# A two-layer transformer on one core: the orders of SyncE, VectorE and GpSimd rewritten, with scratch buffers, the normalization and the last stages moved

## The chip, the cores and the metric

One core of a Trainium2 chip runs the whole program. The metric is device microseconds from start to end of one execution; less is better. The kernel before took 1511.68 us as the median of three runs (1510.90 to 1514.97).

## The reference, cut to what matters

`x` has 4 batches of 512 tokens of 512 features, in fp32. Two layers are applied, each an attention and a dense part, both on a layer norm of the running sum:

```python
x = x + L0_attn(_layernorm(x), qkvw, qkvb, ow, ob)      # 32 heads of 16, no mask
x = x + L0_ffn(_layernorm(x), q_scales, q_vals, bias)   # one dequantized 512x512 matrix
x = x + L1_attn(_layernorm(x), wq, wk, wv, wo)          # 32 heads of 16, rotary, causal
x = x + L1_ffn(_layernorm(x), k0, s0, k1, s1, k2, s2)   # three 512x512 sign matrices, relu between
```

## The kernel before, in words

**Steps.** The attention of both layers is cut into 256 steps: 2 layers x 4 batches x 8 "quads" of 4 heads x 4 key blocks of 128 tokens. Steps 0 to 127 are layer 0, steps 128 to 255 layer 1. In layer 1 key block k sees only queries from k*128 on, so its tiles have 512, 384, 256 and 128 columns.

**Slots.** Every engine walks through the same numbered slots, in order, with a function `slot(s)` of its own (SyncE L401, GpSimd L563, VectorE L697, ScalarE L784, TensorE L925). No engine reorders anything: what stands behind a waiting instruction waits too. In slot s TensorE makes step s (`shifted_tile`, L828, four tiles of transposed scores with the row maximum taken off), the raw scores of step s+6 from which VectorE takes row maxima (`score_pair`, L813; `pair_max`, L597), the weighted sum of step s-1 (`weigh`, L840), in every fourth slot a transpose of the maxima (`max_transpose`, L858), and then one dense unit, if the plan has one (`dense`, L868). Each unit is about a quarter of a stage's one matrix product:

- a PRE stage normalizes a batch (units T0 to T3, 128 tokens each, transposed by TensorE) and makes its queries, keys and values (Q, K, V, four each): 16 units;
- a POST stage of layer 0 makes the output projection (O0 to O3), the next norm (T) and the dense part (F): 12 units;
- a POST stage of layer 1 has O, T, eight hidden units H and four last units Y: 20 units.

`STAGES` gives each stage its first slot. The first stage begins at slot -14 (`FIRST`), so its last two units lie in slots 0 and 1. Layer 1's PRE stages begin at 96, 128, 160 and 176, its POST stages at 194, 214, 234 and 261; 256 to 260 have no unit.

**The data's way.** Q and K units are split in a high and a low part (`stage_hi`, `stage_lo`), stored to DRAM by SyncE (`store_parts`, L358, 3 stores a unit), and read back in the layout of the attention (`load_rows`, L316, four transfers a quad, two slots ahead of the first scores that read them). The row maxima go from PSUM through `max_rows` into `q_rows` (`place_max`, L331, in slots with s%4 == 2, for the step two slots on). A quad's output goes to DRAM (`store_attended`, L338), its row sums come back spread over partitions (`spread_sums`, L347), VectorE inverts them, `store_recs` (L352) stores them. An O unit of a POST stage loads attended values and inverses into `tmp` (`load_attended`, L303); GpSimd multiplies them (`attended`, L489), ScalarE makes the high part, GpSimd the low one (`attended_low`, L503). In layer 1 GpSimd also zeroes the masked triangle of each step (`mask`, L555), and TensorE's `weigh` waits for that.

**What shares what.** All DMAs are issued by SyncE, one after the other. `tmp` has six tiles: 0 and 1 for normalized rows, rotary and hidden units; 2 and 3 for attended values and, in layer 1, for VectorE's rotary products (L657, L658), for which `load_attended` waits on `qk_low`; 4 and 5 for inverses. Weights come in 36 pieces through `raw`; GpSimd splits them (`piece`, L518) in the slot that `PIECES` names, and SyncE loads each two slots before (`load_piece`, L374). For the sign matrices it waits, ahead of every piece, for all pieces before it:

```python
wait(sp, pieces, i if name in ("ffn", "sign") or i and PIECES[i - 1][0] in ("ffn", "sign") else i - 1)
```

GpSimd's order in a slot, before:

```python
reciprocal_root(now T); max_split; low_of_evacuated(done)
attended(soon O); add_bias(soon O); add_bias(now T)
piece(s); mask(s); attended_low(soon O)
```

"done", "now", "soon" are the units of slots s-1, s and s+1. VectorE, before: `evacuate(done)`, `pair_max(…, 0)`, `normalize(now T)`, reciprocal, `pair_max(…, 1)`, `statistics(soon T)`.

## Time and profile before

| what | value |
|---|---|
| median of three runs | 1511.68 us |
| the profiled execution | 1503.1 us, its span 1501.4 us |
| TensorE matmul busy | 1242.4 us (83%) |
| VectorE busy | 916.4 us (61%) |
| ScalarE busy | 656.2 us (44%) |
| GpSimd busy | 483.0 us (32%) |
| mean granted TensorE clock | 0.899 of 2.4 GHz |
| DMA queue of SyncE | 174.57 MB, 42.2% of 16 engines |

The span runs from the first to the last instruction; 1.7 us of the execution lie around it. Busy shares are means over stretches with different limits, so the rows below are taken by stretch. A row of a window gives its bounds and length in us, then the busy us (and number) of TensorE's matmuls, of its weight loads, of VectorE, ScalarE and GpSimd, then the granted TensorE clock as a share of 2.4 GHz, the share of the 16 DMA engines and GB/s. Slot s of the text is found in the trace by the first of its four `st` matmuls (L837): slot 0 begins at 71.1 us, slot 128 at 713.9, slot 255 ends at 1423.4.

### The profile page before, as it was taken

How to read it: one execution, taken by the hardware profiler on the slowest of the kernel's cores; microseconds unless marked ns; L12 is line 12 of the kernel's file. 1: busy time of each engine (PE TensorE's matmuls, PEld its weight loads, DVE VectorE, ACT ScalarE, POOL GpSimd, SP SyncE). 2: the span in 40 equal slices, each digit the busy share in tenths (PEclk: the TensorE clock that was granted, in tenths of full speed). 3: DMA queues.
4: the chain of work that ended last, by engine and by line, in shares of the span. 5: the costliest groups of instructions: out<-in, count | busy, mean ns of one | idle time of the engine just before them, and what ended most of it. 6: DMA issues, size and time to landing. Idle time of an engine off the chain costs nothing.

```text
span 1501.4 us, 19795 instructions
## 1 busy us (share of the span) xinstructions
PE 1242.4 (83%) x6720; PEld 690.0 (46%) x6720; DVE 916.4 (61%) x1356; ACT 656.2 (44%) x1357; POOL 483.0 (32%) x766
## 2 busy tenths in 40 slices
PE   4789889999899889889795788988767978978847
PEld 3435424544455435444452444545434544544435
DVE  4565677567755686567764567776627647647313
ACT  3155566555654464345432343443324424434401
POOL 1032400061106731251323625332244343343332
PEclk9889999999999999899897887979868988988968
DMA  5546534643465454533354334544533252242120
GB/s 158 161 137 202 145 93 115 194 113 101 115 192 150 108 135 115 155 100 101 89 151 139 93 96 114 155 122 114 149 100 78 60 149 59 73 128 59 45 92 28
DMA packets 141684, 175.84 MB, mean 117 GB/s; under 512 B 31224, under 2 KB 65656, under 8 KB 141584
## 3 DMA queue, kind: packets, MB, share of 16 engines
q1 hardware_dynamic: 141584, 174.57, 42.2%
q8 instruction: 55, 0.90, 0.3%
q14 instruction: 45, 0.37, 0.1%
HBM read 96.87 MB, written 76.55 MB: 116 GB/s over the span
## 4 chain that ended last, share of the span: by engine, by line
PE 50%; DVE 14%; DMA 13%; issue 7%; SPq 6%; POOL 6%; ACT 4%; POOLq 0%; DVEq 0%; ACTq 0%
PE o L854 8%; PE d L75 7%; PE st L837 7%; PE d L76 6%; PE d L77 6%; PE s L824 5%; DVE row_max L609 5%; DMA tmp<-recs_dram 4%; DMA out<-xa 2%; DMA qk_parts<-stage_hi 2%; PE d L915 2%; PE s L864 2%; ACT probs L744 2%; PE d L916 2%; DVE tmp L630 2%
## 5 line engine op out<-in xcount | busy, mean ns | idle before, releaser
L744 ACT ACTIVATE probs<-st 128x512 f32<-128x512 f32 (+3 forms) x1024 | 476.9, 515 | 428.8 <-PE st L837 424.1
L609 DVE TENSOR_REDUCE row_max<-s 128x2 f32<-128x1024 f32 (+3 forms) x512 | 518.6, 1020 | 53.9 <-PE s L824 44.8
L837 PE MATMUL st<-q_rows,k_rows 50*128 50x512 f32 (+3 forms) x1024 | 313.3, 417 | 51.3 <-ACT probs L744 30.5
L824 PE MATMUL s<-k_rows,q_rows 48*128 48x512 f32 (+3 forms) x1024 | 291.5, 454 | 35.1 <-DMA k_rows<-qk_parts 26.8
L854 PE MATMUL o<-probs,v_all 128*17 128x512 f32 (+3 forms) x2048 | 244.2, 551 | 52.6 <-POOL probs L560 52.5
L824 PEld LDWEIGHTS s<-k_rows,q_rows 48*128 48x128 f32 x1024 | 126.1, 196 | 230.5 <-issue 170.1
L837 PEld LDWEIGHTS st<-q_rows,k_rows 50*128 50x128 f32 x1024 | 147.7, 199 | 159.6 <-issue 69.4
L75 PE MATMUL d<-w_hi,xT_hi 128*128 128x512 f32 x296 | 135.5, 458 | 18.4 <-issue 18.2
L607 DVE TENSOR_TENSOR s<-s,const 128x256 f32<-128x256 f32 x256 | 108.3, 423 | 45.3 <-PE s L824 44.9
L76 PE MATMUL d<-w_lo,xT_hi 128*128 128x512 f32 x296 | 126.1, 426 | 0.0
L77 PE MATMUL d<-w_hi,xT_lo 128*128 128x512 f32 x296 | 124.8, 422 | 0.0
L75 PE MATMUL d<-xT_hi,w_hi 128*128 128x512 f32 x240 | 104.7, 436 | 4.2 <-DVE tmp L654 2.7
L679 DVE TENSOR_TENSOR xa<-d,xa 128x512 f32<-128x512 f32 x45 | 31.1, 692 | 125.4 <-PE d L77 125.4
L76 PE MATMUL d<-xT_lo,w_hi 128*128 128x512 f32 x240 | 97.9, 408 | 0.0
L77 PE MATMUL d<-xT_hi,w_lo 128*128 128x512 f32 x240 | 97.3, 406 | 0.0
L854 PEld LDWEIGHTS o<-probs,v_all 128*17 128x17 f32 x2048 | 34.8, 97 | 135.1 <-issue 79.2
L471 POOL TENSOR_TENSOR max_parts<-row_max,zeros 128x16 fp32r<-128x16 f32 x64 | 14.3, 223 | 248.0 <-DVE row_max L609 247.9
L559 POOL TENSOR_TENSOR gate<-zeros 128x1 f32<-128x1 f32 x128 | 25.3, 198 | 204.0 <-ACT probs L744 203.2
L493 POOL TENSOR_TENSOR tmp<-tmp 128x512 f32<-128x512 f32 x32 | 40.9, 1278 | 140.3 <-DMA tmp<-recs_dram 140.3
L75 PEld LDWEIGHTS d<-w_hi,xT_hi 128*128 128x128 f32 x296 | 62.9, 212 | 46.3 <-issue 32.8
L560 POOL TENSOR_SCALAR_AFFINE_SELECT probs<-probs 128x512 f32<-128x512 f32 x128 | 81.7, 638 | 0.0
L776 ACT ACTIVATE xT_hi<-tmp 128x512 fp32r<-128x512 f32 x32 | 20.2, 631 | 135.9 <-POOL tmp L493 83.6
(137 smaller groups left out, 1548.5 us busy)
## 6 DMA issues: line engine op xcount, KB each, us to landing
qk_parts<-stage_hi SPq DMA_DIRECT2D x128, 256.0 KB
q_rows<-qk_parts SPq DMA_DIRECT2D x128, 192.0 KB, 3.6
k_rows<-qk_parts SPq DMA_DIRECT2D x128, 192.0 KB, 4.5
qk_parts<-stage_lo SPq DMA_DIRECT2D x64, 256.0 KB
att_dram<-o_rows SPq DMA_DIRECT2D x64, 256.0 KB, 2.8
xa<-in_L_attn_x SPq DMA_DIRECT2D x32, 256.0 KB, 4.3
tmp<-att_dram SPq DMA_DIRECT2D x32, 256.0 KB
tmp<-recs_dram SPq DMA_DIRECT2D x32, 256.0 KB
```

The lines of the kernel that those rows point to most:

```text
L75: pe.matmul(out, lhs_hi, rhs_hi, start=first, stop=False)
L76: pe.matmul(out, lhs_hi, rhs_lo, start=False, stop=False)
L77: return pe.matmul(out, lhs_lo, rhs_hi, start=False, stop=last)
L493: step = pool.tensor_tensor(vals, vals, tmp[:, 4 + m % 2, :], ALU.mult)
L560: pool.affine_select(diagonal, diagonal, [[0, QH], [1, P]], ALU.is_ge, 0.0, base=0, channel_multiplier=-1).then_inc(masked, 1)
L607: dve.tensor_tensor(diagonal, diagonal, masked_by, ALU.add).then_inc(mask_added, 1)
L609: dve.reduce_max(row_max[:, v % 2, qt, first:first + 2], s_banks[:, 2 * i:2 * i + 2, 0:n], AX_X)\
L679: dve.tensor_tensor(xa[:, u.n, :], src[:, :], xa[:, u.n, :], ALU.add).then_inc(bank_free, 1)
L744: act.activation(probs[:, i % 2, h, q0:T], st_bank[h % 2][:, q0:T], ACT.Exp, scale=SCALE)\
L824: mm = pe.matmul(s_banks[:, bank, 0:n], q_rows[at:at + QK_ROWS, v % 3, pair, qt * P:(qt + 1) * P], k_rows[at:at + QK_ROWS, v % 3, pair, 0: ...
L837: pe.matmul(st_bank[h % 2][:, q0:T], k_rows[at:at + MAX_ROWS, v % 3, h // 2, k * P:(k + 1) * P], q_rows[at:at + MAX_ROWS, v % 3, h // 2, q ...
L854: mm = pe.matmul(o_bank[32 * h:32 * h + HD + 1, q0:T], v_all[:, gb % 3, k, 8 * g + QH * quad + h, :], probs[:, i % 2, h, q0:T], start=k == ...
```

## The change

- **Plan.** The first stage begins at slot -16. Layer 1's PRE stages of batches 2 and 3 begin at 162 and 180 (160 and 176 before), its POST stages at 198, 219, 242 and 263 (194, 214, 234 and 261). POST1 puts T0 between O2 and O3. The pieces of `wo` and of the signs move 2 and 4 slots back.
- **SyncE.** In a slot come first `load_attended` (3 slots ahead for O0 and O1, 2 for O2 and O3; 2 before) and `load_rows`, then `load_x` (5 ahead for T, 2 or 1 for O; 3 before), `spread_sums`, `store_parts` (in layer 1 three slots after the unit; one before), `store_x`, `load_piece`, `store_recs`, `store_attended`, `place_max`. Twelve transfers of -1.0 rows become two.
- **Buffers.** VectorE's rotary products go to `stage_lo`, read as fp32, not to `tmp` 2 and 3; so its evacuation of an odd Q or K waits until earlier parts are stored, and `load_attended` no longer waits for `qk_low`. `stats` and `mean_var` have four tiles (two before).
- **Normalization.** `normalize` moves from VectorE to GpSimd, a slot earlier.
- **VectorE.** Statistics come 3 slots (PRE) or 2 slots (POST) ahead; the last two rotary instructions (`combine`) come behind the slot's maxima.
- **GpSimd.** New order, below. **ScalarE** makes the rotary's high parts a slot later.

```diff
-FIRST = -14
+FIRST = -16
-POST1 = ([("O", n) for n in range(4)] + [("T", n) for n in range(4)] + [("H", n) for n in range(8)]
-         + [("Y", n) for n in range(4)])
+POST1 = ([("O", 0), ("O", 1), ("O", 2), ("T", 0), ("O", 3), ("T", 1), ("T", 2), ("T", 3)]
+         + [("H", n) for n in range(8)] + [("Y", n) for n in range(4)])
-    (PRE1, 1, 2, 0, 160), (PRE1, 1, 3, 0, 176),
-    (POST1, 1, 0, 1, 194), (POST1, 1, 1, 1, 214), (POST1, 1, 2, 1, 234),
-    (POST1, 1, 3, 1, STEPS + 5),
+    (PRE1, 1, 2, 0, 162), (PRE1, 1, 3, 0, 180),
+    (POST1, 1, 0, 1, 198), (POST1, 1, 1, 1, 219), (POST1, 1, 2, 1, 242),
+    (POST1, 1, 3, 1, STEPS + 7),
...
+W0_AT = {FIRST + 2: 0, FIRST + 4: 1, FIRST + 6: 2}
+ROWS_AT = {FIRST + 6: 0, FIRST + 8: 1, -3: 2}
...
-          + [("sign", n, k, 193 + KT * n + k) for n in range(3) for k in range(KT)])
+          + [("sign", n, k, 197 + KT * n + k) for n in range(3) for k in range(KT)])
...
                     wait(sp, at_low, m - 1)
-                    wait(sp, qk_low, pairs_until(u.stage))
...
+                    done, turned_at = AT.get(s - 1), AT.get(s - 3)
+                    for u in (AT.get(s + 2), AT.get(s + 3)):
+                        if u and u.kind == "O" and u.slot - s == (3 if u.n < 2 else 2):
+                            load_attended(u)
+                    if s > 0 and s % QT == 0 and s // QT + 2 < QUADS:
+                        load_rows(s // QT + 2)
+                    for u in (AT.get(s + 5), AT.get(s + 2), AT.get(s + 1)):
+                        if u and u.slot - s == x_ahead(u):
+                            load_x(u)
...
+                    if s % QT == 1 and QT < s <= STEPS + 1:
+                        spread_sums(s // QT - 1)
+                    if done and done.kind in "QK" and done.layer == 0:
                         store_parts(done)
+                    if turned_at and turned_at.kind in "QK" and turned_at.layer == 1:
+                        store_parts(turned_at)
+                    if s in ROWS_AT:
+                        load_rows(ROWS_AT[s])
                     if done and done.kind in ("F", "Y"):
                         store_x(done)
+                    if s + 2 in PIECE_AT:
+                        load_piece(PIECE_AT[s + 2])
+                    if s % QT == 3 and 2 * QT - 1 <= s <= STEPS + 3:
+                        store_recs(s // QT - 1)
                     if s % QT == 0 and 0 < s <= STEPS:
                         store_attended(s // QT - 1)
...
@@ gpsimd @@
+                def normalize(u):
+                    t = order_of("T", u.idx)
+                    pool.wait_ge(rstd_done, t + 1)
+                    if u.n >= 2:
+                        pool.wait_ge(unit_done, FIND[u.stage, "T", u.n - 2] + 1)
+                    else:
+                        wait(pool, qk_low, pairs_until(u.stage))
+                        wait(pool, hid_low, hidden_until(u.stage))
+                        wait(pool, unit_done, max([v.idx for v in UNITS[:u.idx] if v.kind == "T"], default=-1) + 1)
+                    pool.tensor_scalar(tmp[:, u.n % 2, :], xa[:, u.n, :], mean_var[:, t % QT, 0:1], rstd[:, t % 2, 0:1],
+                                       ALU.subtract, ALU.mult).then_inc(xn_done, 1)
...
                     if s % QT == 2 and 0 <= s + 2 < STEPS:
                         max_split((s + 2) // QT)
-                    if done:
-                        low_of_evacuated(done)
+                    if done and done.kind == "H":
+                        low_of_hidden(done)
+                    if soon and soon.kind == "T":
+                        reciprocal_root(soon)
+                        normalize(soon)
                     if soon and soon.kind == "O":
                         attended(soon)
...
+                    if pair:
+                        low_of_turned(twice, 0)
+                    if STEPS // 2 <= s < STEPS:
+                        mask(s)
+                    if pair:
+                        low_of_turned(twice, 1)
+                    if soon and soon.kind == "O":
+                        attended_low(soon)
+                    if now and now.kind == "O" and now.layer == 0:
+                        pool.wait_ge(x_in[now.n], 16 * (now.stage + 1))
+                        add_bias(now, 0, ob_added)
                     if now and now.kind == "T" and now.layer == 0 and STAGES[now.stage][3]:
                         pool.wait_ge(xn_done, order_of("T", now.idx) + 1)
                         add_bias(now, 1, fb_added)
                     if s in PIECE_AT:
                         piece(PIECE_AT[s])
-                    if STEPS // 2 <= s < STEPS:
-                        mask(s)
-                    if soon and soon.kind == "O":
-                        attended_low(soon)
@@ vector: evacuation of an odd Q or K of layer 1 @@
-                            wait(dve, at_low, order_of("O", u.idx))
-                            dve.tensor_tensor(tmp[:, 2, :], src[:, :], sin, ALU.mult).then_inc(rope_step, 1)
-                            dve.tensor_tensor(tmp[:, 3, :], src[:, :], cos, ALU.mult).then_inc(bank_free, 1)
+                            for e in range(2):
+                                dve.wait_ge(parts_out[e], 48 * (16 + pair // 2))
+                            dve.tensor_tensor(turn[0], src[:, :], sin, ALU.mult).then_inc(rope_step, 1)
+                            dve.tensor_tensor(turn[1], src[:, :], cos, ALU.mult).then_inc(bank_free, 1)
```

## Rows read from the trace of the kernel before

**Rows 1.** Busy time of TensorE on the page.
```profile
PE 1242.4 (83%) x6720; PEld 690.0 (46%) x6720; DVE 916.4 (61%) x1356; ACT 656.2 (44%) x1357; POOL 483.0 (32%) x766
```

**Rows 2.** Windows before slot 0, slots 0-127, 128-255, after: us, busy, PEclk, DMA.
```profile
0.00:71.10 71.10, 40.71 (x164) 28.95 (x164) 35.97 (x50) 14.52 (x24) 5.01 (x19) 0.93 0.54 159
71.10:713.90 642.80, 579.84 (x3168) 295.08 (x3169) 419.86 (x501) 349.93 (x649) 185.95 (x236) 0.97 0.48 134
713.90:1423.40 709.50, 578.03 (x3220) 333.62 (x3220) 440.78 (x773) 280.74 (x666) 267.67 (x485) 0.85 0.39 104
1423.40:1501.40 78.00, 43.80 (x170) 32.35 (x168) 19.75 (x33) 11.01 (x19) 24.34 (x26) 0.76 0.18 58
```

**Rows 3.** Who waited for whom: us in total, times, longest us.
```profile
POOL tmp L493 <- DMA tmp<-recs_dram: 140.3, 26, 14.1
...
PE o L854 <- POOL probs L560: 52.5, 29, 8.9
...
PE d L878 <- DVE tmp L630: 39.9, 41, 7.1
...
PE s L864 <- DVE row_max L609: 31.0, 37, 2.5
```

**Rows 4.** Timeline of slots 193 to 195, SyncE, GpSimd and TensorE.
```profile
1087.58 0.63 SPq L312 DMA_DIRECT2D tmp<-recs_dram  x1
...
1094.18 1.26 POOL L493 TENSOR_TENSOR tmp<-tmp 128x512 f32<-128x512 f32 x1 [12.77 <-DMA tmp<-recs_dram]
...
1112.61 0.62 POOL L553 TENSOR_SCALAR w_hi<-raw 128x512 fp32r<-128x512 uint8 x1
...
1113.26 1.41 SPq L335 DMA_DIRECT2D q_rows<-max_rows  x2
...
1115.97 0.79 PE L837 MATMUL st<-q_rows,k_rows 50*128 50x512 f32 x1 [5.85 <-DMA q_rows<-max_rows]
```

**Rows 5.** Windows of slots 0-5, 100-114, 128-143, 146-157, 160-175, 176-191, 194-213, 214-255.
```profile
71.10:103.40 32.30, 26.83 (x133) 12.33 (x133) 22.04 (x29) 16.48 (x31) 9.37 (x14) 0.84 0.59 180
556.20:658.40 102.20, 89.25 (x437) 49.34 (x436) 56.58 (x68) 43.27 (x80) 27.32 (x31) 0.90 0.49 135
713.90:800.20 86.30, 74.36 (x432) 44.67 (x432) 62.56 (x112) 35.89 (x85) 25.52 (x54) 0.92 0.41 111
807.60:890.30 82.70, 57.76 (x316) 34.34 (x316) 41.75 (x75) 26.66 (x63) 38.67 (x62) 0.76 0.39 103
896.90:984.20 87.30, 77.22 (x432) 46.14 (x432) 62.95 (x112) 35.61 (x85) 37.50 (x64) 0.88 0.47 129
984.20:1076.80 92.60, 79.90 (x433) 47.69 (x432) 63.43 (x113) 35.76 (x84) 27.32 (x57) 0.83 0.45 122
1084.30:1206.20 121.90, 92.99 (x501) 52.77 (x502) 67.70 (x117) 44.99 (x107) 49.48 (x87) 0.81 0.35 88
1206.20:1423.40 217.20, 181.33 (x1009) 102.07 (x1008) 126.01 (x220) 90.74 (x218) 83.61 (x152) 0.87 0.31 85
```

**Rows 6.** Undisturbed windows: Q/K/V slots 167-170, H 245-248, Y 230-233, empty 144-145.
```profile
936.70:956.90 20.20, 19.53 (x117) 12.12 (x116) 13.73 (x22) 8.31 (x20) 8.81 (x14) 1.00 0.59 166
1379.90:1398.80 18.90, 17.51 (x101) 9.90 (x100) 12.47 (x21) 9.16 (x22) 8.58 (x14) 1.00 0.07 17
1297.60:1314.30 16.70, 16.41 (x103) 9.43 (x102) 12.47 (x21) 7.71 (x19) 3.61 (x8) 1.00 0.36 97
800.20:807.60 7.40, 4.74 (x33) 1.86 (x32) 5.70 (x10) 4.18 (x9) 2.40 (x5) 0.87 0.79 221
```

**Rows 7.** A one-input GpSimd instruction and VectorE's normalization, by source line (ns min/median/max).
```profile
L514 POOL TENSOR_SCALAR w_hi<-raw x24: 1485/1512/1748, 87.8 to 939.6; 128x512 fp32r<-128x512 f32 x24
...
L630 DVE TENSOR_SCALAR tmp<-xa,mean_var,rstd x64: 536/538/1607, 6.5 to 1467.2; 128x512 f32<-128x512 f32 x64
```

**Rows 8.** Timeline behind the last step: inverses stored, attended values multiplied.
```profile
1429.81 0.55 SPq L356 DMA_DIRECT2D recs_dram<-recs  x1
...
1438.92 1.26 POOL L493 TENSOR_TENSOR tmp<-tmp 128x512 f32<-128x512 f32 x1 [14.12 <-DMA tmp<-recs_dram]
```

More of the change, by code:

```diff
@@ L146, with x_ahead, stats_ahead @@
           + [("qkv", n, k, 84 + KT * n + k) for n in range(3) for k in range(KT)]
-          + [("wo", 0, k, 162 + 2 * k) for k in range(KT)]
-          + [("sign", n, k, 193 + KT * n + k) for n in range(3) for k in range(KT)])
+          + [("wo", 0, k, 164 + 2 * k) for k in range(KT)]
+          + [("sign", n, k, 197 + KT * n + k) for n in range(3) for k in range(KT)])
 PIECE_AT = {slot: i for i, (_, _, _, slot) in enumerate(PIECES)}
+def x_ahead(u):
+    post = STAGES[u.stage][3]
+    if u.kind == "T" and not post:
+        return 5
+    return (1 if u.layer else 2) if u.kind == "O" else 0
+def stats_ahead(u):
+    return 2 if STAGES[u.stage][3] else 3
 def pieces_until(name):
@@ L450, in _ @@
                 sp.dma_start(const[:, :], io["consts"][:, 0:KEPT]).then_inc(const_in, 16)
-                for s in range(FIRST - 3, END + 1):
+                for s in range(FIRST - 5, END + 1):
                     slot(s)
@@ L474, in max_split, with low_of_hidden, low_of_turned @@
                         .then_inc(parts_ready, 1)
[L476 to L487 removed]
+                def low_of_hidden(u):
+                    h, o = order_of("H", u.idx), u.n % KT
+                    hi, lo = (w2_hi[:, 1, o, :], w2_lo[:, 1, o, :]) if u.n < KT else (xT_hi[:, o, :], xT_lo[:, o, :])
+                    pool.wait_ge(hid_high, h + 1)
+                    pool.tensor_tensor(lo, tmp[:, h % 2, :], hi, ALU.subtract).then_inc(hid_low, 1)
+                def low_of_turned(u, e):
+                    pair = order_of("QK", u.idx) - 33
+                    pool.wait_ge(qk_high, 32 + pair + e + 1)
+                    pool.tensor_tensor(stage_lo[:, e, :], tmp[:, e, :], stage_hi[:, e, :], ALU.subtract).then_inc(qk_low, 1)
                 def attended(u):
@@ L591, in _ @@
                 pool.wait_ge(const_in, 16)
-                for s in range(FIRST - 1, END + 1):
+                for s in range(FIRST - 3, END + 1):
                     slot(s)
@@ L596, in _ @@
             def _(dve):
+                turn = [stage_lo[:, e, :].bitcast(F32) for e in range(2)]
                 def pair_max(j, i):
@@ L689, in evacuate, with combine @@
                                                  ALU.mult, ALU.add).then_inc(bank_free, 1)
+                def combine(u):
+                    pair = order_of("QK", u.idx) - 32
+                    dve.wait_ge(rope_step, pair + 1)
+                    dve.tensor_tensor(tmp[:, 0, :], tmp[:, 0, :], turn[0], ALU.subtract).then_inc(turned, 1)
+                    dve.wait_ge(bank_free, u.idx + 1)
+                    dve.tensor_tensor(tmp[:, 1, :], tmp[:, 1, :], turn[1], ALU.add).then_inc(turned, 1)
                 def w0_low(n):
@@ L697, in slot @@
                 def slot(s):
[L698 removed]
+                    done = AT.get(s - 1)
                     if s == FIRST + 5:
@@ L715, in slot @@
                         pair_max(s + LEAD, 1)
-                    if soon and soon.kind == "T":
-                        statistics(soon)
-                for s in range(FIRST - 1, END + 1):
+                    if done and done.kind in "QK" and done.layer == 1 and done.n % 2:
+                        combine(done)
+                    for u in (AT.get(s + 3), AT.get(s + 2)):
+                        if u and u.kind == "T" and u.slot - s == stats_ahead(u):
+                            statistics(u)
+                    if s in W0_AT:
+                        w0_low(W0_AT[s])
+                for s in range(FIRST - 3, END + 1):
                     slot(s)
@@ L795, in slot @@
                         copy_out(s // QT - 1)
-                    if done and done.kind in "QK" and done.layer == 1 and done.n % 2:
-                        turned_high(done)
+                    if twice and twice.kind in "QK" and twice.layer == 1 and twice.n % 2:
+                        turned_high(twice)
                     if 0 <= s < STEPS:
@@ L803, in slot @@
                         attended_high(soon)
-                for s in range(FIRST - 1, END + 1):
+                for s in range(FIRST - 3, END + 1):
                     slot(s)
```

94 lines of the change are left out of this document (21 added, 73 removed).

## The prediction, made before the changed kernel was run

> **What bounds the kernel now.** I read the page first. TensorE is busy 83% of the span [rows 1], so it is the engine to follow, and the time to be had is its idle time of 1501.4 - 1242.4 = 259 us, plus what a halved clock adds. Next the windows by stretch [rows 2]: layer 0's 128 slots take 642.8 us with 579.8 us of matmuls at clock 0.97. Layer 1's attention has a triangle to do, five eighths of layer 0's columns, yet its 128 slots take 709.5 us for the same 578.0 us of matmuls at clock 0.85. So most of the loss is in layer 1, as idle time and as clock: at 0.85 the granted clock is at its lower level of 1.2 GHz for 30% of the stretch. Then the waits [rows 3]: GpSimd's product of attended values waits 140.3 us for the transfer of the inverses, TensorE's `weigh` 52.5 us for GpSimd's mask, TensorE's transposes 39.9 us for VectorE's normalization, `max_transpose` 31.0 us for VectorE's maxima.
>
> The timeline shows how the first two are one [rows 4]. SyncE issues the inverses at 1087.58; it stood behind six stores of K3 and four transfers of rows. They are there at 1094.18, 12.77 us after GpSimd was free. The mask of that step stands behind it in GpSimd's queue, and `weigh` behind the mask. Later a second knot: `load_piece` waits for the piece of the next slot (1112.61), which stands behind the next attended product; `place_max` stands behind `load_piece` and goes at 1113.26, 0.03 us after that piece ends; TensorE idles 5.85 us until 1115.97. The stretches where POST stages begin are thus slow [rows 5]: slots 146 to 157 take 82.7 us at clock 0.76, slots 194 to 213 121.9 us at 0.81.
>
> **What slots cost undisturbed** [rows 6]: four Q/K/V slots of layer 1 20.2 us (5.05 each; O and F alike), four H slots 18.9, four Y slots 16.7, two empty ones 7.4 (I take 3.5 each for many). A T slot of layer 1 I estimate at 4.0 us, between the empty 3.7 and the H slot's 4.7. Replaced windows are summed from these; a wait that stays is added.
>
> **Layer 1, term by term.**
> - *PRE stages of batches 1 to 3.* Before 86.3 + 87.3 + 92.6 = 266.2 us [rows 5]. After: 16 + 60.6 undisturbed, plus 2.4 for new waits, so 79 each, 237: **-29**. The new waits: the low part of a pair's second tile now comes behind the mask, 2 us into the next slot, and the next even Q or K needs it before it may write `tmp`; and the odd one waits for the stores, now two slots later. VectorE is busy 13.7 of 20.2 us in four such slots [rows 6], so most is absorbed; where the maxima's transpose follows, about 2 us show.
> - *Slots 146 to 157.* Undisturbed 12 slots are 8 x 5.05 + 4 x 3.4 = 54. O0's and O1's loads now have three slots, and nothing in front. GpSimd gets the normalization besides and falls some 3 us behind its masks in O and T slots; rows for slot 146 are issued behind O1's loads. I add 7: 61 for 82.7, **-22**.
> - *First POST1 stage (now 198 to 217).* Undisturbed 4 x 5.05 + 16 + 2 x 18.9 + 16.7 = 90.5. Here I expect the second knot to stay, and to be tied tighter: `load_piece` still waits, in slot s, for the piece of slot s+1, and that piece now stands behind mask and low part, so it ends about 1.5 to 2.7 us into slot s+2. `place_max` in slot s is behind it and then needs 1.4 + 1.3 us (issue and landing before 1115.97) [rows 4]. It is needed as slot s+2 begins. `load_rows` of the next slot and O2's and O3's loads are late by the same lag. Followed: O2's loads leave 4 us into slot 199, its product holds the mask of 199, the mask the piece, the piece `place_max`: TensorE stands some 12 us ahead of slot 200, then 3 to 5 us ahead of 202, 204, 206 and 208, with half the clock in between for some 8 us net: 36 in all, 126.5 for 121.9, **+5**. Its price can be 0 (if SyncE's lag is absorbed) to 50.
> - *Slots 214 to 255.* Before, 217.2 us hold 40 units and two empty slots [rows 5]. After: batch 1's stage 90.5; 14 units of batch 2 in slots 242 to 255, 20 for O, 16 for T and 22 for H0 to H5 (most of them without new scores), 58. **-69**. Six units, H6, H7 and Y, leave the loop.
> - *Empty slots.* 14, where 6 stood outside the windows above: 49 for 22 (7.4 a pair): **+27**.
>
> Layer 1: -29 - 22 + 5 - 69 + 27 = **-88**.
>
> **Layer 0's slots.** Slots 0 and 1 lose their units and the lag that made slot 3 wait: 32.3 [rows 5] becomes 23, **-9**. Slots 100 to 114, 102.2 us: the wait for `qk_low` in `load_attended`, with `place_max` behind it, goes with `tmp` 2 and 3 free; 12 Q/K/V slots at 5.3, then 16.5 for three O slots, with small waits 83: **-19**. Normalization off VectorE, and the 39.9 us of rows 3 spread over its stages, gives 1.5 us for each of three PRE stages, and shorter SyncE lags some 9 more in the other stretches: **-14**, an estimate. Sum **-42**. In slots 84 to 91 I expect nothing: GpSimd has a weight piece of 2.8 us in each slot (1.51 [rows 7] and a two-input instruction, 1.26 to judge by L493 [rows 4]) and now the normalization too, in place of waits of like length for VectorE.
>
> **Ends.** In front of slot 0 the two more slots cost nothing, as V0 and V1 fill the wait for the first rows; ten issues fewer and the earlier weights: **-3**. Behind slot 255, `store_recs` of the last quad now stands behind Y0's store, and Y0 needs H7's low part on GpSimd. I estimate 4 us, a little under an H slot's 4.7 [rows 6], by which the inverses go later than at 1429.81 [rows 8], and with them the product at 1438.92. T0 between O2 and O3 and the earlier statistics give some 3 back: **+1**.
>
> **What the moved instruction costs.** GpSimd's normalization is not in the trace. Nearest is a one-input fp32 instruction of the same size, 1.51 us (1.49 to 1.75); VectorE's own takes 0.54 [rows 7]. I take 1.65, as it has two scalars from memory, with 0.54 and 1.75 as bounds. In the loop it lies a slot ahead and is hidden by the slot; in the two ends it is on the chain eight times. The Trainium skill (GPSIMD Engine Reference, Engine selection) holds against this move that elementwise work belongs on VectorE, and calls one-input work on GpSimd roughly line-rate; by that last rule the two ends would be some 6 us shorter. The row with 1.51 us for 512 columns speaks for the slower price.
>
> **The sum**: -88 - 42 - 3 + 1 = -132 us. The profiled execution took 1503.1 us, 8.6 less than the median of 1511.7. Against the median: 1511.7 - 132 = **1380 us** (against the profiled execution, 1371).
>
> **Rivals.**
> 1. *The piece knot does not bite.* SyncE catches up, the first POST1 stage runs near 90.5: 36 less, **1344 us**. For: only five of the 12 pieces are in front of something urgent. Against: in the trace `place_max` goes 0.03 us after the piece.
> 2. *The waits change places.* The loads are early, but GpSimd now has 1.65 us more in T slots in front of each mask, and VectorE waits for stores. Then the POST starts keep some 10 us each (four, with 5 us of halved clock each, 60 in all), and the PRE stages 6: **1446 us**. For: VectorE's T slots and GpSimd's O slots are already as long as TensorE's. Against: the 12.77 us were a late transfer, not work.
> 3. *Slower than before: rotary scratch in `stage_lo`.* VectorE's evacuation of each odd Q or K waits until the previous pair's six stores, issued in the very slot before, have landed; the maxima stand behind it, and TensorE behind these. In the 12 places where a pair follows another of its stage I expect up to 1.5 us. From 11 us each on it eats the whole gain: at 13 us, 1380 + 156 = **1536 us**. Against: an issue takes 0.63 us and the slowest landing of rows 4 6.6, together 10.4 from the first of the six, most of it in slots that pass anyway.
>
> **How the numbers follow.** Forecast 0.68, rival 1 0.12, rival 2 0.16, rival 3 0.04. The forecast's own range is 1345 to 1410 (knot 0 to 50, layer 0's estimate by half). To leave out no more than 2 in 10 I take 1325 to 1450. A measurement of this kernel can tell about 0.3% from no change. Faster 0.95, same 0.01, slower 0.04.
>
> **What the profile would show.** Right: GpSimd's wait for the inverses under 40 us; no transpose of a T waiting for VectorE; clock over 0.92 in layer 1 outside the first POST1 stage; in slots 198 to 208 TensorE waits for `place_max` and rows, each issued just after a sign piece; last inverses stored behind a store of `out`. Wrong: VectorE's rotary instructions waiting for `qk_parts` for over 5 us, `weigh` waiting for masks as before, or a normalization on GpSimd over 2 us.

## The result and the profile after

The changed kernel takes 1468.32 us as the median of four runs (1467.85 to 1477.69), the kernel before 1513.33 beside it (1510.90 to 1515.08): ratio 0.971 [0.967, 0.975], 45 us faster. The forecast was 1380 (1325 to 1450): the sign is right, the gain a third of the -132 forecast, and the time 18 us above the range.

The profiled execution was the slowest of the four (1477.69 us, span 1476.0, mean clock 0.898; the others 0.907 to 0.909). So the pair of profiles shows -25 us where the medians show -45; the tables below account for the -25. A stretch of the same work differs by some us from profile to profile, so where the profiles of other kernels have the same work, their range is given.

The page of the changed kernel, busy time:

```profile
PE 1250.7 (85%) x6720; PEld 695.0 (47%) x6720; DVE 885.9 (60%) x1292; ACT 651.5 (44%) x1357; POOL 620.9 (42%) x830
```

GpSimd is 137.9 us busier than in [rows 1], VectorE only 30.5 less. The windows that answer to [rows 2] (before slot 0, slots 0 to 127, 128 to 255, behind):

```profile
0.00:79.60 79.60, 47.72 (x188) 34.64 (x188) 35.37 (x49) 15.57 (x26) 17.06 (x26) 0.92 0.57 171
79.60:706.20 626.60, 574.79 (x3144) 292.28 (x3145) 404.85 (x474) 346.66 (x648) 246.63 (x266) 0.96 0.49 134
706.20:1390.90 684.70, 570.71 (x3165) 325.07 (x3165) 422.58 (x734) 276.67 (x664) 320.18 (x505) 0.84 0.40 106
1390.90:1476.00 85.10, 57.52 (x224) 42.97 (x224) 23.14 (x36) 12.58 (x22) 37.07 (x34) 0.86 0.20 65
```

Start +8.5, layer 0 -16.2, layer 1 -24.8, end +7.1. Layer 1's clock has not risen. By stretch, to [rows 5]: slots 0-5, 100-114, then 128-143, 146-157, 162-177, 180-195, 198-217, 219-238, 242-255:

```profile
79.60:104.50 24.90, 21.50 (x108) 8.84 (x109) 18.98 (x22) 15.57 (x30) 12.46 (x14) 0.76 0.46 139
559.30:645.30 86.00, 81.06 (x437) 44.90 (x436) 57.34 (x68) 43.00 (x81) 30.62 (x31) 1.00 0.54 155
706.20:796.70 90.50, 79.45 (x433) 46.73 (x434) 59.74 (x104) 34.43 (x83) 30.13 (x53) 0.85 0.39 107
804.90:873.20 68.30, 58.98 (x318) 35.61 (x318) 39.97 (x72) 25.95 (x63) 45.18 (x65) 0.83 0.45 118
887.30:980.20 92.90, 81.69 (x432) 48.77 (x432) 61.41 (x107) 34.55 (x83) 43.49 (x67) 0.82 0.45 121
986.70:1073.80 87.10, 75.37 (x434) 44.62 (x434) 59.35 (x104) 34.04 (x82) 33.25 (x58) 0.89 0.46 131
1082.00:1211.80 129.80, 95.77 (x500) 53.91 (x500) 66.44 (x114) 45.31 (x107) 57.61 (x94) 0.78 0.32 84
1215.00:1312.30 97.30, 85.07 (x503) 49.13 (x502) 66.03 (x115) 44.33 (x107) 48.28 (x78) 0.93 0.38 92
1321.50:1390.90 69.40, 57.44 (x317) 31.21 (x317) 32.52 (x59) 30.38 (x75) 38.02 (x58) 0.84 0.25 68
```

The first POST1 stage is still the slowest per slot; the PRE stages take 270.5 us together, more than before's 266.2. Who waited for whom, for [rows 3]:

```profile
POOL tmp L518 <- DMA tmp<-recs_dram: 63.5, 18, 10.9
...
PE st L866 <- DMA q_rows<-max_rows: 37.8, 13, 10.6
PE s L893 <- DVE row_max L643: 36.9, 39, 2.3
...
PE d L907 <- POOL tmp L490: 14.6, 4, 8.7
...
PE o L883 <- POOL probs L585: 13.9, 17, 2.4
...
PE d L75 <- DVE stage_lo L683: 12.0, 8, 2.3
```

The wait for inverses fell from 140.3 us to 63.5 and that for masks from 52.5 to 13.9: the change does what it set out to do. TensorE's transposes wait 14.6 us for GpSimd in place of 39.9 for VectorE. The last row has no counterpart before, and the normalization shows a price outside my bounds (source line, ns min/median/max):

```profile
L490 POOL TENSOR_SCALAR tmp<-xa,mean_var,rstd x64: 2085/2092/2634, 6.4 to 1439.8; 128x512 f32<-128x512 f32 x64
```

In slots 199 and 200 the piece knot bites as forecast (timeline of GpSimd, SyncE, TensorE):

```profile
1103.49 0.62 POOL L578 TENSOR_SCALAR w_hi<-raw 128x512 fp32r<-128x512 uint8 x1
...
1104.14 1.42 SPq L349 DMA_DIRECT2D q_rows<-max_rows  x2
...
1106.85 0.79 PE L866 MATMUL st<-q_rows,k_rows 50*128 50x512 f32 x1 [10.64 <-DMA q_rows<-max_rows]
...
1123.45 0.80 PE L853 MATMUL s<-k_rows,q_rows 48*128 48x512 f32 x2 [5.34 <-DMA k_rows<-qk_parts]
```

The transfer of the maxima goes 0.03 us after the piece ends, and TensorE has stood 10.64 us; four more waits follow up to the start of slot 208, of 6.16 and 2.84 us for maxima and of 5.34 and 4.32 for rows of K.

### The profile page after: what moved, and what is told of

It is laid out like the page before. It is cut to its first block, busy times and chain, and to the rows that moved or that the text cites. A ratio compares the mean times of both kernels' runs of the same rounds, so it can differ in the third digit from the quotient of the medians.

```text
span 1476.0 us, 19844 instructions
## 1 busy us (share of the span) xinstructions
PE 1250.7 (85%) x6720; PEld 695.0 (47%) x6720; DVE 885.9 (60%) x1292; ACT 651.5 (44%) x1357; POOL 620.9 (42%) x830
## 4 chain that ended last, share of the span: by engine, by line
PE 45%; DMA 15%; POOL 12%; DVE 9%; SPq 9%; issue 6%; ACT 5%; POOLq 0%; DVEq 0%; ACTq 0%
PE st L866 8%; PE o L883 7%; PE d L75 6%; PE d L76 5%; PE d L77 5%; DVE row_max L643 4%; DMA sums_dram<-o_rows 3%; POOL tmp L490 3%; DMA tmp<-recs_dram 3%; PE s L853 3%; ACT probs L773 3%; DMA qk_parts<-stage_lo 2%; SPq L386 2%; PE s L893 2%; DMA q_rows<-max_rows 2%
## 5 line engine op out<-in xcount | busy, mean ns | idle before, releaser
L866 PE MATMUL st<-q_rows,k_rows 50*128 50x512 f32 (+3 forms) x1024 | 383.1, 441 | 73.4 <-DMA q_rows<-max_rows 37.8
L853 PE MATMUL s<-k_rows,q_rows 48*128 48x512 f32 (+3 forms) x1024 | 343.5, 432 | 26.8 <-DMA k_rows<-qk_parts 19.5
L866 PEld LDWEIGHTS st<-q_rows,k_rows 50*128 50x128 f32 x1024 | 174.8, 199 | 374.1 <-ACT probs L773 233.0
L883 PE MATMUL o<-probs,v_all 128*17 128x512 f32 (+3 forms) x2048 | 251.8, 566 | 15.3 <-POOL probs L585 13.9
L853 PEld LDWEIGHTS s<-k_rows,q_rows 48*128 48x128 f32 x1024 | 155.5, 200 | 34.8 <-DMA k_rows<-qk_parts 20.9
L490 POOL TENSOR_SCALAR tmp<-xa,mean_var,rstd 128x512 f32<-128x512 f32 x64 | 134.4, 2100 | 31.5 <-PE d L907 25.4
L584 POOL TENSOR_TENSOR gate<-zeros 128x1 f32<-128x1 f32 x128 | 24.9, 194 | 203.7 <-ACT probs L773 203.0
L75 PE MATMUL d<-xT_hi,w_hi 128*128 128x512 f32 x232 | 100.4, 433 | 2.0 <-DVE xT_lo L661 1.5
L76 PE MATMUL d<-xT_lo,w_hi 128*128 128x512 f32 x232 | 94.0, 405 | 0.0
L77 PE MATMUL d<-xT_hi,w_lo 128*128 128x512 f32 x232 | 93.3, 402 | 0.0
L893 PE MATMUL s<-const,max_parts 128*8 128x128 f32 x256 | 44.0, 300 | 44.3 <-DVE row_max L643 36.9
```

Source lines behind the costliest of these rows:

```text
L75: pe.matmul(out, lhs_hi, rhs_hi, start=first, stop=False)
L76: pe.matmul(out, lhs_hi, rhs_lo, start=False, stop=False)
L77: return pe.matmul(out, lhs_lo, rhs_hi, start=False, stop=last)
L490: pool.tensor_scalar(tmp[:, u.n % 2, :], xa[:, u.n, :], mean_var[:, t % QT, 0:1], rstd[:, t % 2, 0:1], ALU.subtract, ALU.mult).then_inc(xn ...
L853: mm = pe.matmul(s_banks[:, bank, 0:n], q_rows[at:at + QK_ROWS, v % 3, pair, qt * P:(qt + 1) * P], k_rows[at:at + QK_ROWS, v % 3, pair, 0: ...
L866: pe.matmul(st_bank[h % 2][:, q0:T], k_rows[at:at + MAX_ROWS, v % 3, h // 2, k * P:(k + 1) * P], q_rows[at:at + MAX_ROWS, v % 3, h // 2, q ...
```

## The experiments

My theory after this result: the steps that I had forecast happened; the missing gain went to (a) a normalization of 2.09 us on GpSimd, (b) VectorE's wait for `stage_lo`, which holds the one PSUM bank into which TensorE writes all dense units, (c) the knot, which I had left in my sum, and (d) orders of SyncE at both ends. The rival: that these waits cover for each other, or that the clock alone makes the time, and then taking them away singly gives little. All kernels but the last are the changed kernel with the edit named; the kernel before ran beside each, with medians of 1508 to 1515 us. "Against the changed kernel" compares with 1468.3, which was measured beside 1513.3. As the kernel before moves by 7 us between these groups of runs, a difference of a few us against 1468.3 is not told from none.

**The normalization back on VectorE**, still a slot ahead, between the two `pair_max`:

```diff
@@ gpsimd @@
                     if soon and soon.kind == "T":
                         reciprocal_root(soon)
-                        normalize(soon)
...
@@ vector @@
                     if 0 <= s + LEAD < STEPS:
                         pair_max(s + LEAD, 0)
+                    if soon and soon.kind == "T":
+                        normalize(soon)
```

> Only edit to the changed kernel: the normalization goes back to VectorE, still a slot ahead (between the slot's two maxima). Theory A (GpSimd's normalization, 2.09 us in the trace against VectorE's 0.54, is what ate the gain: it stands in front of the masks in T slots and on the chain at both ends): slot 0 begins about 4 us earlier, the tail is 4 us shorter, masks in T slots wait less, 15 to 25 us faster than the changed kernel's 1468. Rival: VectorE is as full as GpSimd in T slots and the waits only change engine: within 5 us of 1468.

Measured: 1456.50 us (1454.33 to 1458.89), ratio 0.961 [0.957, 0.965]; -12 against the changed kernel. The instruction, on VectorE:

```profile
L708 DVE TENSOR_SCALAR tmp<-xa,mean_var,rstd x64: 534/541/1508, 6.1 to 1420.3; 128x512 f32<-128x512 f32 x64
```

It takes a quarter of GpSimd's 2.09. What it held up is seen in slot 129 of the changed kernel:

```profile
711.47 2.09 POOL L490 TENSOR_SCALAR tmp<-xa,mean_var,rstd 128x512 f32<-128x512 f32 x1 [8.22 <-PE d L907]
713.52 0.20 POOL L584 TENSOR_TENSOR gate<-zeros 128x1 f32<-128x1 f32 x1
713.66 0.65 POOL L585 TENSOR_SCALAR_AFFINE_SELECT probs<-probs 128x512 f32<-128x512 f32 x1
...
714.45 1.91 PE L883 MATMUL o<-probs,v_all 128*17 128x512 f32 x8 [2.26 <-POOL probs L585]
```

GpSimd waits until TensorE has transposed T0, whose buffer T2 takes, then normalizes T2, and the mask stands behind it; `weigh` waits 2.26 us. In the experiment TensorE's waits for masks fall from 13.9 to 5.9 us in all and those for normalized rows from 14.6 to 8.5, while those of `max_transpose` for VectorE's maxima rise from 36.9 to 44.0. Slots 128 and 129 take 6.6 us in place of 12.0, but the clock was at half there in the changed kernel and is at half in slots 131 and 132 in the experiment: slots 127 to 132 take 29.5 and 28.4 us. The gain is plainest in slots 80 to 91, where GpSimd also splits a weight piece in eight of the twelve slots (the changed kernel, then the experiment):

```profile
466.00:531.90 65.90, 58.80 (x319) 31.17 (x318) 39.53 (x47) 32.70 (x61) 58.54 (x53) 0.95 0.49 129
462.10:523.60 61.50, 57.51 (x317) 30.75 (x316) 43.09 (x51) 32.38 (x61) 50.00 (x49) 0.97 0.54 144
```

The seven other kernels below with GpSimd's normalization have 65.8 to 71.9 us there, the three others with VectorE's 59.7 to 62.5. Slot 0 begins at 75.5 us, where the seven have 77.5 to 79.1 (the one with the edited start aside). The Trainium skill (GPSIMD Engine Reference, Engine selection) puts elementwise work on VectorE, and this run agrees, by 12 us.

**The knot untied**: only the first of a sign matrix's four pieces loads anything, the whole matrix, into one of the two tiles of `raw`. It now waits only for the pieces that had this tile (for the third matrix, those of the first); the other three wait for nothing.

```diff
-                    wait(sp, pieces, i if name in ("ffn", "sign") or i and PIECES[i - 1][0] in ("ffn", "sign") else i - 1)
+                    if name == "sign":
+                        if k == 0:
+                            wait(sp, pieces, i - KT if n else i)
+                    else:
+                        wait(sp, pieces, i if name == "ffn" or i and PIECES[i - 1][0] == "ffn" else i - 1)
```

> Only edit: SyncE waits for earlier pieces only ahead of the sign pieces that it really loads (k = 0), and there only for those that hold its buffer. Theory B (the load of a piece waits for the piece of the next slot, and the maxima and rows behind it are late): slots 198 to 217 fall from 130 us to 95, the run from 1468 to about 1435. Rival: SyncE is late there from its own load of issues, and attended values hold the masks: 10 us at most.

Measured: 1443.32 us (1440.62 to 1448.06), ratio 0.953 [0.949, 0.957]; -25. Windows of its slots 198 to 217 and 219 to 238:

```profile
1078.80:1180.00 101.20, 87.95 (x501) 50.38 (x501) 65.73 (x114) 44.63 (x107) 57.48 (x94) 0.89 0.40 106
1183.30:1275.80 92.50, 82.65 (x501) 47.48 (x500) 66.13 (x115) 44.60 (x107) 48.05 (x78) 0.96 0.38 95
```

129.8 us become 101.2 at clock 0.89 for 0.78. The knot costs 28.6 us here, where my sum had 36. What is left, 101.2, is still 10.7 above my undisturbed sum of 90.5.

**The rotary's scratch in `raw`** in place of `stage_lo`, free of the stores; the pieces of `wo` come 12 slots earlier so that `raw` is free in time.

```diff
-          + [("wo", 0, k, 164 + 2 * k) for k in range(KT)]
+          + [("wo", 0, k, 152 + 2 * k) for k in range(KT)]
...
-                turn = [stage_lo[:, e, :].bitcast(F32) for e in range(2)]
+                turn = [raw[:, e, :] for e in range(2)]
...
-                            for e in range(2):
-                                dve.wait_ge(parts_out[e], 48 * (16 + pair // 2))
+                            dve.wait_ge(pieces, pieces_until("wo" if u.b > 1 else "qkv"))
```

(SyncE's loads of `wo` and of the first signs wait on `turned` in turn.)

> Rotary scratch in the two weight landing buffers instead of stage_lo, so the evacuation of an odd Q or K waits for no store; the wo pieces move to slots 152 to 158 to leave these buffers free. Theory C (that wait holds the one dense bank: TensorE waits 2.2 us for L683 before V1, V2, V3, and the clock drops behind): these waits vanish, the three masked PRE stages become 15 to 25 us shorter together. Rival: VectorE is late in any case there, since the maxima and the combination follow: under 6 us.

Measured: 1449.39 us (1442.86 to 1467.37), ratio 0.961 [0.953, 0.968]; -19, or -21 without its slowest run, which is 1.7% above its fastest. Its slots 128 to 143 take 78.9 us, the forecast's 79, where the changed kernel has 90.5 and the others that use `stage_lo` 85.5 to 91.5. The three PRE stages take 247.4 us together for 270.5 (258.0 to 272.1 in the others):

```profile
700.90:779.80 78.90, 72.31 (x434) 43.18 (x434) 59.42 (x104) 34.10 (x83) 30.02 (x53) 0.96 0.44 123
```

The wait that went, in the changed kernel, VectorE, then TensorE:

```profile
754.45 0.69 DVE L682 TENSOR_TENSOR stage_lo<-d,angles 128x512 f32<-128x512 f32 x1 [3.79 <-DMA qk_parts<-stage_lo]
755.06 0.68 DVE L683 TENSOR_TENSOR stage_lo<-d,angles 128x512 f32<-128x512 f32 x1
...
755.79 0.50 PE L75 MATMUL d<-w_hi,xT_hi 128*128 128x512 f32 x1 [2.14 <-DVE stage_lo L683]
```

VectorE stands 3.79 us for a store of the pair before; TensorE's next unit (a V) needs the bank that L683 empties, and starts as that ends.

**All three together.**

> The three edits together: normalization on VectorE, piece waits only where a load follows, rotary scratch in the weight landing buffers. Alone they gave -12, -25 and -19 us against 1468. If they are independent, 1412; if they share the halved clock or a wait, 1425 to 1440.

Measured: 1413.50 us (1404.54 to 1420.48), ratio 0.939 [0.934, 0.943]; -55, where the single runs add up to -56. By the ratios to the kernel before beside each, it is -49 where the single ones add up to -58, each ratio uncertain by 6 to 12 us. So within the scatter the three costs stand side by side; a small overlap is not excluded. The PRE stages take 243.6 us.

**The clock alone**: in layer 1's empty slots TensorE gets four idle matmuls of 512 columns, which nobody reads.

```diff
+                    elif STEPS // 2 <= s < STEPS - 2:
+                        pe.wait_ge(bank_free, max(v.idx for v in UNITS if v.slot < s) + 1)
+                        for k in range(KT):
+                            pe.matmul(d_bank[:, :], w2_hi[:, 1, k, 0:P], w2_hi[:, 1, k, :], start=k == 0, stop=k == KT - 1)
```

> Adds four 512-column matmuls on a free bank to each empty slot of layer 1 (work that nobody reads, some 0.9 us a slot, 12 slots, 11 us if none of it hides). Theory D (the granted clock falls in stretches of empty and T slots because TensorE has little work there, not because of one long wait): the half-clock stretches at 702, 880, 986, 1078 and 1317 us shrink, mean clock rises by over 0.015, time equal or up to 15 us faster in spite of the added work. Rival (the clock falls only behind long waits): same clock, 4 to 11 us slower.

Measured: 1467.94 us (1458.14 to 1474.02), ratio 0.968 [0.963, 0.974]; 0 against the changed kernel. Layer 1's slots 128 to 255:

```profile
700.00:1382.00 682.00, 567.35 (x3254) 327.09 (x3247) 427.18 (x746) 280.42 (x672) 323.63 (x511) 0.89 0.40 106
```

Clock 0.89 for 0.84 and still 682 us for 684.7. So the rival that the clock falls only behind long waits is out: work in the light slots raised it. But the run does not show that the lost clock costs nothing. Slots 160 to 162 (two empty, then T0), the changed kernel, then the experiment:

```profile
879.70:892.50 12.80, 11.48 (x56) 5.04 (x56) 10.80 (x22) 6.57 (x14) 5.65 (x12) 0.50 0.56 144
878.10:888.50 10.40, 9.18 (x65) 4.52 (x64) 10.09 (x21) 5.94 (x14) 5.70 (x12) 1.00 0.69 178
```

At full clock they are 2.4 us shorter, with more matmuls in them. All 14 empty slots together take 49.9 us for 49.4: here the idle matmuls cost about what their clock gives back. Equal medians therefore leave open what the clock alone is worth; to show it, the clock would have to rise without added work.

**The end.** The last inverses are stored first in their slot, ahead of Y0's store, and behind the last step the residual rows are loaded ahead of the attended values.

```diff
+                    if s == STEPS + 3:
+                        store_recs(s // QT - 1)
                     if done and done.kind in ("F", "Y"):
                         store_x(done)
...
```

> Only edit, behind the last step: SyncE stores the last inverses ahead of Y0's output, and loads the residual rows of an O unit ahead of the next attended values. Theory E (what is behind slot 255 grew by 7 us because the inverses leave at +11.6 instead of +4.3 and O1's rows come late): the stretch behind slot 255 falls from 85 us to 77 or less, the run by 6 to 10 us. Rival: GpSimd is the chain there, and nothing under 2 us is gained.

Measured: 1470.62 us (1466.16 to 1476.97), ratio 0.975 [0.971, 0.979]; +2, no gain. The stretch behind slot 255 takes 82.5 us; the kernels in which neither this nor the normalization was touched have 82.9 to 85.7. In the changed kernel the inverses leave right behind the store of `out`, 11.6 us after slot 255 ends (1390.9); before they left 6.4 us after it (1429.81 [rows 8] less 1423.4 [rows 2]):

```profile
1402.13 0.34 SPq L316 DMA_DIRECT2D out<-xa  x1
1402.52 0.55 SPq L370 DMA_DIRECT2D recs_dram<-recs  x1
```

**The start.** The rows of quad 2 go two slots earlier (-5 for -3), and six loads of constants from slot -2 to slot 20.

```diff
-ROWS_AT = {FIRST + 6: 0, FIRST + 8: 1, -3: 2}
+ROWS_AT = {FIRST + 6: 0, FIRST + 8: 1, -5: 2}
...
-                    if s == -2:
+                    if s == 20:
```

> Only edit, in front of the first step: the rows of the third quad are asked for at slot -5 again (as before the change; -3 after it), and angles, biases and scales at slot 20 instead of -2. Theory F (the first maxima leave SyncE at 71.2 us behind 17 transfers and land after 8.4 us among them): slot 0 begins at about 72 instead of 79.6, the run is 6 to 9 us shorter. Rival: the normalization on GpSimd starts everything 2 to 4 us late, and slot 0 stays at 77 or more.

Measured: 1462.23 us (1453.29 to 1471.28), ratio 0.969 [0.964, 0.975]; -6, though its runs reach on both sides of the changed kernel's, and by the ratios it is only -2. In the trace the effect is plain: slot 0 begins at 71.7 us in place of 79.6 (77.5 to 79.1 in other kernels with the same start). In the changed kernel:

```profile
67.95 1.39 SPq L445 DMA_DIRECT2D s_in<-in_L_ffn_s  x3
...
71.24 1.43 SPq L349 DMA_DIRECT2D q_rows<-max_rows  x2
...
79.63 0.79 PE L866 MATMUL st<-q_rows,k_rows 50*128 50x512 f32 x1 [7.64 <-DMA q_rows<-max_rows]
```

The first maxima stand behind rows, constants and stores in SyncE's queue, and TensorE waits 7.64 us.

**The rotary chain a slot or two earlier** (high and low parts and stores directly behind the unit, `combine` ahead of the maxima):

```diff
-                    if done and done.kind in "QK" and done.layer == 0:
+                    if done and done.kind in "QK":
                         store_parts(done)
-                    if turned_at and turned_at.kind in "QK" and turned_at.layer == 1:
-                        store_parts(turned_at)
...
```

> Changed kernel with the rotary chain at its old times (the combination right behind the evacuation, high part, low part and stores each a slot earlier, the low part ahead of the mask), scratch still in stage_lo. Theory C (the stores come too late to free the scratch): TensorE's waits before V1 to V3 vanish as in the run with other scratch, but maxima come later again: masked PRE stages 5 to 15 us shorter together. Rival (any use of stage_lo as scratch costs this): waits of 2 us at V stay.

Measured: 1469.38 us (1467.12 to 1470.20), ratio 0.974 [0.971, 0.977]; +1. The waits at V are gone (only 0.4 us is left of them in its list of waits), but the raw scores wait longer for rows of K, 41.4 us for the changed kernel's 19.5:

```profile
PE s L850 <- DMA k_rows<-qk_parts: 41.4, 7, 9.0
```

The three PRE stages take 258.0 us for 270.5, but slots 100 to 114, 146 to 157 and 198 to 217 together 12 us more. One wait paid for the other: here my second rival, of waits that change places, is what happened.

**The output bias first in GpSimd's slot**, where the change had put it last:

```diff
                         max_split((s + 2) // QT)
+                    if now and now.kind == "O" and now.layer == 0:
+                        pool.wait_ge(x_in[now.n], 16 * (now.stage + 1))
+                        add_bias(now, 0, ob_added)
...
```

> Changed kernel with GpSimd's output bias of an O unit of layer 0 back near the head of its slot, ahead of the next unit's attended product (the change had put it last). Theory G (VectorE's evacuation of O waits 33 us in total for that bias, the maxima stand behind it and their transpose waits 1.5 to 1.8 us in the third O slot, once halving the clock): slots 48 to 59, 80 to 91, 112 to 127 and 146 to 157 together 8 to 15 us shorter, the run 8 to 12. Rival: then the attended product or the low part is late instead, under 3 us.

Measured: 1466.11 us (1463.49 to 1470.01), ratio 0.969 [0.964, 0.973]; -2, within the scatter. VectorE waited 33.2 us in all for the bias and no longer does; TensorE's wait for the maxima falls only from 36.9 to 31.2 us. Two stretches did get shorter, slots 48 to 59 (57.0 us for 61.9) and 146 to 157 (64.5 for 68.2), but slots 127 to 132 took 32.9 for 29.5, and the median does not show the gain.

**The best version**: normalization on VectorE, knot untied, scratch in `raw`, and the edits of end, start and bias.

> The run with three edits (1413.5) plus the order behind the last step, the order in front of the first, and the output bias. Measured or expected alone: 2, 6 and 8 to 12 us. Independent: 1395. If they only move the waits: 1405 to 1413.

Measured: 1393.07 us (1390.61 to 1404.32), ratio 0.922 [0.916, 0.927]: -75 against the changed kernel. By stretch, as above:

```profile
0.00:69.70 69.70, 47.54 (x188) 34.55 (x188) 37.18 (x53) 15.53 (x26) 5.60 (x20) 0.95 0.59 177
69.70:690.00 620.30, 570.56 (x3144) 290.42 (x3145) 418.97 (x503) 347.00 (x648) 189.22 (x240) 0.98 0.50 138
690.00:1314.70 624.70, 551.57 (x3165) 315.27 (x3165) 438.06 (x761) 276.73 (x664) 264.99 (x478) 0.89 0.44 116
1314.70:1393.50 78.80, 57.29 (x225) 42.90 (x224) 25.88 (x40) 12.66 (x22) 28.76 (x30) 0.87 0.22 71
```

Start, end and bias, worth -6, +2 and -2 alone, bring 20 us on top of the three by the medians, more than their sum. The two profiles differ by 9.2 only (spans 1402.7 and 1393.5), and the start covers that: slot 0 begins 4.8 us earlier and slots 0 to 5 take 5.3 less. With the three's runs spread over 16 us, the other 11 stay open.

**The same with the idle matmuls.**

> The run before it in this list plus four idle matmuls in each empty slot of layer 1. Clock theory: the granted clock rises by 0.01 or more and the time stays or falls by up to 8 us. Rival (empty slots are short because nothing is in them): 5 to 11 us slower.

Measured: 1394.97 us (1390.19 to 1399.49), ratio 0.922 [0.917, 0.926]; +2 against the one above, at a mean clock of 0.941 for 0.928 in the profiled runs. Again more clock and equal time, with the idle matmuls in it.

**The knot alone in the kernel before**, the same edit of `load_piece`:

> The kernel before, with nothing changed but the waits ahead of sign pieces (only where a load follows). The knot was there before: slots 194 to 213 fall from 122 us to about 105, the run by 12 to 18 us. Rival (the late attended values of that stage are the whole cause, as before.py asks for them late): under 5 us.

Measured: 1497.28 us (1490.08 to 1511.02), the kernel before beside it 1512.56, ratio 0.991 [0.987, 0.995]; -15. Its slots 194 to 213:

```profile
1090.90:1199.20 108.30, 88.90 (x500) 50.30 (x500) 67.37 (x117) 44.66 (x107) 49.63 (x87) 0.84 0.39 98
```

108.3 us for 121.9 [rows 5]. So the knot was older than the change, and its price was 13.6 us of the profile then and 28.6 now (15 and 25 by the medians). That the new order of GpSimd, with the piece last, made the difference is likely but was not tried by itself.

## Why the prediction was wrong

| step | forecast | measured (profiles) | what showed it |
|---|---|---|---|
| PRE stages, batches 1 to 3 | 237 | 270.5 | 247.4 with the scratch in `raw` |
| slots 146 to 157 | 61 | 68.3 | 64.7 with VectorE's normalization, 64.5 with the bias first, 61.7 in the best version |
| first POST1 stage | 126.5 | 129.8 | 101.2 without the knot |
| slots 219 to 238 | 90.5 | 97.3 | not tested singly; 92.5 to 98.6 in the other kernels |
| slots 242 to 255 | 58 | 69.4 | not tested |
| empty slots | 49 | 49 | |
| layer 0 | -42 | -16.2 | partly, see below |
| start | -3 | +8.5 | start and normalization experiments |
| end | +1 | +7.1 | no edit alone |

The misses add up to 106 us in the profiled execution, against 88 by the medians (1468.3 for 1380). The best version, with six edits, takes 1393.1 us, 13 above the forecast.

**"After: 16 + 60.6 undisturbed, plus 2.4 for new waits, so 79 each"** failed, the largest miss: 33.5 us over three stages. The wait of an odd Q or K for its stores I did see, but I weighed it only against the maxima, as VectorE's spare time would absorb it, and in rival 3 again "the maxima stand behind it". What stands behind it first is the dense bank: VectorE is the one who empties it, and TensorE's next unit needs it. The pause is 2.1 to 2.3 us in the longer cases, and the clock was at 0.81 and 0.67 in slots 137 and 140, where two of these lie. With the scratch elsewhere slots 128 to 143 take 78.9 us (that run moves the `wo` pieces too, which lie in slots 152 on, behind this stage), and the three stages 247.4: 23 of the 33.5 us, though in slots 162 to 177 (92.9 us, then 85.2) GpSimd also lost the four `wo` pieces. Of the rest, 4 went with the two other edits (243.6), and nearly 7 stay open. So rival 3's place was right, and so was its "up to 1.5 us" a place, roughly (12.0 us in 8 waits, the longest 2.3); but my sum had less than that, and nothing for the clock behind it. The 11 us a place that would have made the change a loss did not come: the whole gain it ate was 19 us.

**"I take 1.65, with 0.54 and 1.75 as bounds"** failed: 2.09 us. The nearest row was a one-input instruction with one operation and a constant; this one has two operations and two scalars read from memory, and takes 0.58 us more. I had taken 0.14 for that, and nothing in the trace excluded more. "In the loop it lies a slot ahead and is hidden by the slot" failed too: for T2 and T3 its start waits for the transpose of two tiles before, which ends the slot ahead, so it starts only as its own slot begins, and that slot's mask is behind it. Together 12 us. And "in the two ends it is on the chain eight times" never reached my sum: at 1.65 us for 0.54 that is 9 us, at the measured 2.09 12 us, and neither my -3 for the start nor my +1 for the end holds it; nor does the "some 6 us shorter" follow from them (8 x 1.11 is 8.9). On VectorE it let slot 0 begin 2 to 4 us earlier. By the Trainium skill (GPSIMD Engine Reference, Engine selection) one-input work runs there at roughly line rate; the measured 2.09 against VectorE's 0.54 speaks against it for this form, and the measurement decides.

**"-3" at the start** failed: I counted issues and not what `place_max` of slot -2 stands behind. Six constants and the rows of quad 2 are ahead of it: 6 to 8 us, to which the normalization adds its 2 to 4.

**"-14, an estimate" in layer 0** failed. The two placed terms came near: slots 0 to 5 took 24.9 us (23), slots 100 to 114 86.0 (83), together -23.6 for -28. The remainder was +7.4, not -14. "Shorter SyncE lags" was a hope with no row behind it. In slot 15 the maxima of slot 16 go behind six stores,

```profile
157.02 1.22 SPq L379 DMA_DIRECT2D qk_parts<-stage_hi  x2
...
163.48 2.45 SPq L349 DMA_DIRECT2D q_rows<-max_rows  x2
```

and TensorE waits 2.88 us, which it did not before; slots 6 to 17 take 76.5 us for 70.1. Every kernel of the new order has slots 6 to 17 at 74 to 78 us; no experiment undid it.

**Slots 219 to 255** were summed from undisturbed slots with nothing added, although the loads of O0 and O1 are now issued just ahead of a quad's rows. In slot 242 (11.7 us) TensorE waits for K:

```profile
1317.48 0.97 SPq L342 DMA_DIRECT2D k_rows<-qk_parts  x2
...
1326.37 0.79 PE L853 MATMUL s<-k_rows,q_rows 48*128 48x512 f32 x2 [4.33 <-DMA k_rows<-qk_parts]
```

The rows land 8 us after their issue, where the median of the profile's page for them is 4.5; four loads of `tmp` were issued in the 4 us ahead. That these are the cause was not tested, and the slot takes 11.7 to 13.7 us in every kernel of the new order.

**"Inverses 4 us later" at the end**: the store was late as forecast, but the experiment that took this away gave 2.6 us of the profile's end (85.1 to 82.5), within what profiles of the same end differ by, and nothing in the median. Nor did the normalization alone (82.3). The three edits together, without this one, have an end of 79.1, and with it 78.8. What holds the end stays open.

**Rival 2** had each of the four stretches where a POST stage begins some 10 us longer, besides the halved clock. I compare them with their undisturbed sums. They are 14.3, 10.7 (without the knot), 6.8 and 11.4 us above: I gave this rival 0.16, and its size came near. Its mechanism, normalizations ahead of masks, did so in part only: masks hold TensorE for 13.9 us in all, and slot 242 waits for rows of K.

What held: the knot's mechanism, place and about its size (the rival that it does not bite is refuted). That its stage came out at 129.8 for 126.5 is luck in part, as 7 us too much for the knot made up for 10.7 too little for the rest. Also held: the wait for inverses cut by more than half (63.5 us, though I had said under 40); the transposes no longer wait for VectorE (though 14.6 us for GpSimd); no gain in slots 80 to 91 (65.9 us for 67.1); the empty slots. The line that I had written for "wrong", a normalization over 2 us, is the one that came true, and "clock over 0.92 outside the first POST1 stage" did not: it was 0.82 to 0.93.

## What to carry to other kernels

When a wait is added on an engine, list everything that the engine hands back, not only what stands behind it in its queue: here the PSUM bank it empties decided, not the maxima. A sum made of undisturbed slots is a floor, and the stretches where a POST stage begins came out 7 to 14 us above it; what the traces showed of stretches with the same unit mix is the better middle. When orders are rebuilt, one line of waiting for "all pieces before" can cost more than the order gains, so look there first. Untying it was worth 15 us in the old order and 25 in the new.

## What was not expected of the hardware

- A GpSimd instruction of one 128x512 fp32 input takes 1.51 us with one operation and a constant [rows 7] and 2.09 us with two operations and two scalars from memory; the two differences were not separated. A product of two such inputs takes less than either, 1.26 us [rows 4].
- TensorE's clock fell to its lower level of 1.2 GHz with hardly any idle time ahead: it was there for 20.5 us from 702.3 us on, in slots 127 to 131 (empty, then T), of which TensorE was busy for 17.6; none of its waits in the 10 us ahead was over 0.7 us, and one of 2.26 came within:

```profile
702.30:722.80 20.50, 17.64 (x79) 7.02 (x77) 12.76 (x23) 9.20 (x20) 11.06 (x17) 0.50 0.24 53
```

  In the knot and the end experiments, with the same work in these slots, it stayed at full level in slots 127 and 128 and was at half in 130 and 131.

- A higher mean clock, bought with idle matmuls, bought no time: 0.907 to 0.924 in the one pair of kernels and 0.932 to 0.941 in the other (medians of four runs), with times 0 and 2 us apart. The same slots were 2.4 us shorter at the full clock (12.80 and 10.40 us, slots 160 to 162), so the clock is worth something there; the idle matmuls cost about as much.
